# One program for all stages: the last block's softmax beside V's projection and the first two routing tiles

## The edit

The attention stage and the later stages become one program for each engine, in one block. The last block's pairs 0 and 1 are scored at positions 20 and 23 of its own step, within V's projection; pairs 2 and 3 and the weighing of all four stand in steps 0 and 1 of routing. From position 17 on (the hook `early`) the attention of tile 0 is loaded and split, and so are the first three of the seven weight pieces for routing; four pieces get their low part from GpSimd in place of VectorE. ScalarE in place of VectorE copies the last block's weighed values. Memory is placed by hand for that, and two of four staging buffers for the routing weights are left. The diff without changes of indentation, cut to its core (the order is SyncE, GpSimd, ScalarE, VectorE, TensorE from `load_job` on):

```diff
-PAIR_ALONE = [0, 1, 3, 4]
 SUMMED, TURNED, SPLIT, WEIGHED = 1, 2, 3, 5
+PAIR_OWN = (20, 23)
...
-            step(Step(NBLK), False, True, False)
...
+                for i in due_own(n, 0, more):
+                    scores(b, i)
...
-    w_landed = [sem(f"w_landed{i}") for i in range(4)]
+    w_landed = [sem(f"w_landed{i}") for i in range(2)]
...
+    POOL_JOBS = KC // 2
 
-    EARLY = 3
+    def lo_sem(m):
+        if m < POOL_JOBS:
+            return attended["w_lo_pool"], len(ON_POOL) + m + 1
+        return w_lo_made, m - POOL_JOBS + 1
...
+        def load_job(m):
+            if m >= 2:
+                sp.wait_ge(*lo_sem(m - 2))
+            sp.dma_start(staged(m), jobs[m][0].rearrange("(k p) n -> p k n", p=P)).then_inc(w_landed[m % 2], 16)
+        def early(n):
+            if n == QKC + 1:
+                load_attn(Step(0))
+                load_job(0)
+                load_job(1)
+            if n == QKC + 4:
+                load_job(2)
         def first():
-            load(Step(0))
-            sp.dma_start(bo_row[:], b_o.to_broadcast([P, D])).then_inc(row_landed, 16)
-            for m, (source, _, _, _) in enumerate(jobs):
+            load_x(Step(0))
+            load_attn(Step(1))
 
-                sp.wait_ge(w_lo_made, max(m - 3, 0))
-                sp.dma_start(staged(m), source.rearrange("(k p) n -> p k n", p=P)
-                             ).then_inc(w_landed[m % 4], 16)
-                if m == 3:
-                    load(Step(1))
+            sp.wait_ge(attended["wo_lo_made"], KC)
+            sp.dma_start(bo_row[:], b_o.to_broadcast([P, D])).then_inc(row_landed, 16)
+            load_job(3)
+            load_x(Step(1))
+            load_job(4)
+            load_job(5)
...
+        def split_job(m):
+            pool.wait_ge(w_hi_made, m + 1)
+            pool.tensor_scalar(staged(m), staged(m), SCALE, None, ALU.mult).then_inc(attended["w_scaled"], 1)
+            pool.wait_ge(attended["w_scaled"], len(ON_POOL) + m + 1)
+            pool.tensor_tensor(jobs[m][3], staged(m), jobs[m][2], ALU.subtract).then_inc(attended["w_lo_pool"], 1)
+        def early(n):
+            if n in (QKC + 3, QKC + 5, QKC + 7):
+                split_job((n - QKC - 3) // 2)
+        lower, divide = attend[1](pool, early)
...
         def first():
+            divide(LAST, 1)
             pool.wait_ge(bo_made, 1)
             add_bias(Step(0))
+            set_constants()
+            split_job(3)
 
         def step(t, up, down):
-            if not (isinstance(t.times(1), int) and t.base + 1 >= NT):
+            own = t.base + 2 if t.register is None and t.base < 2 else None
+            if own == 3:
+                lower(LAST, own)
+            if own != 3 and not (isinstance(t.times(1), int) and t.base + 1 >= NT):
                 add_bias(t.plus(1))
             deviation(t)
+            if own == 2:
+                lower(LAST, own)
+            if own is not None:
+                divide(LAST, own)
+            if own == 3:
+                add_bias(t.plus(1))
...
+        def early(n):
+            if n in (QKC + 2, QKC + 4, QKC + 7):
+                split_weights([(n - QKC - 2) // 2])
+            if n == QKC + 5:
                 split_attn(Step(0))
+        exps, split_probs, keep_attn = attend[2](act, early)
...
+            exps(LAST, 1)
+            split_probs(LAST, 1)
             act.wait_ge(row_landed, 16)
 
             act.activation(bo_row[:], bo_row[:], ACT.Copy, scale=gates[:, 0:1]).then_inc(bo_made, 1)
-            split_weights(range(0, EARLY))
+            split_weights([3])
...
+        def step_0(t):
+            split_attn(t.plus(1))
+            split_weights([4, 5])
+            keep_attn(LAST, 0)
+            exps(LAST, 2)
+            split_y(t)
+            split_probs(LAST, 2)
+        def step_1(t):
+            split_attn(t.plus(1))
+            keep_attn(LAST, 1)
+            exps(LAST, 3)
+            keep_attn(LAST, 2)
+            score_of(t.plus(-1))
+            split_probs(LAST, 3)
+            gate_hidden(t.plus(-1))
+            keep_attn(LAST, 3)
+            split_y(t)
+            split_weights([6])
...
+        def early(n):
+            if n == QKC + 5:
                 split_attn(Step(0))
-            split_weights(range(0, EARLY))
-            dve.wait_ge(consts_made, 6)
+        maxima, inverses, turn_probs, split_probs = attend[3](dve, early)
...
+            inverses(LAST, 1)
+            turn_probs(LAST, 1)
+            split_probs(LAST, 1)
...
+        def step_0(t):
+            split_attn(t.plus(1))
+            sum_up(t)
+            maxima(LAST, 2)
+            norm(t)
+            inverses(LAST, 2)
+            turn_probs(LAST, 2)
+            split_y(t)
+            split_probs(LAST, 2)
+            split_weights([4, 5])
+        def step_1(t):
+            split_attn(t.plus(1))
+            maxima(LAST, 3)
+            sum_up(t)
+            inverses(LAST, 3)
+            dve.wait_ge(consts_made, 6)
+            route(t.plus(-1))
+            norm(t)
+            turn_probs(LAST, 3)
+            split_probs(LAST, 3)
+            gate_hidden(t.plus(-1))
+            split_y(t)
+            split_weights([6])
...
+            pe.wait_ge(attended["wo_lo_made"], KC)
+            pe.wait_ge(attended["odd_kept"], NBLK * UNITS - 2)
...
             project(t, 0)
+            if t.register is None and t.base == 1:
+                weigh(LAST, 1)
+                scores(LAST, 3)
             if down_it:
                 if not is_held(t.plus(-2)):
...
                 shared_down(t.plus(-2))
             project(t, 1, range(KC // 2, KC)).then_inc(o_made, 1)
+            if t.register is None and t.base < 2:
+                weigh(LAST, 2 * t.base)
+            if t.register is None and t.base == 0:
+                scores(LAST, 2)
             if up_it:
                 gate(t.plus(-1))
                 if not is_held(t.plus(-1)):
                     shared_up(t.plus(-1))
+            if t.register is None and t.base == 1:
+                weigh(LAST, 3)
```

More of the change, by code:

```diff
@@ L104, with due, due_own @@
 EARLY_W = 10
-def due(n, lag, proj):
-    return [i for i, s in enumerate(PAIR if proj else PAIR_ALONE) if s + lag == n]
+def due(n, lag):
+    return [i for i, s in enumerate(PAIR) if s + lag == n]
+def due_own(n, lag, more):
+    return [i for i, s in enumerate(PAIR_OWN) if s + lag == n and not more]
 def unit(n):
@@ L153, in tile_at, with attention_phase @@
     return [slots.index(n)] if n in slots else []
-def attention_phase(nc, persistent, gains, wq_wo, x, ctx_t, w_qkv, b_qkv, b_v, w_o, v_dram, attn_dram):
+def attention_phase(nc, ctx, persistent, gains, wq_wo, x, ctx_t, w_qkv, b_qkv, b_v, w_o, v_dram, attn_dram):
     ident, gates, apart = persistent["ident"], persistent["gates"], persistent["apart"]
-    with ExitStack() as ctx:
-        def sb(name, shape, dt):
-            return ctx.enter_context(nc.sbuf_tensor(name, shape, dt))
-        def ps(name, shape, dt=F32):
[L163 to L210, removed]
@@ new lines, in attention_phase, with sb, sem, weights @@
+    place_at = [PHASE_BASE]
+    def sb(name, shape, dt):
+        at = place_at[0]
+        place_at[0] = (at + prod(shape[1:]) * BYTES[dt] + 31) // 32 * 32
+        return nc.alloc_sbuf_tensor_at(name, shape, dt, offset=at)
+    def sem(name):
+        return ctx.enter_context(nc.semaphore(name))
+    wk_wv = [sb(f"wk_wv_{part}", [P, 2, KC, D], F16) for part in ("hi", "lo")]
+    def weights(i):
+        return [wq_wo[i][:], wk_wv[i][:, 0], wk_wv[i][:, 1]]
+    w_hi, w_lo = weights(0), weights(1)
@@ new lines, in attention_phase @@
+    bias = sb("bias", [P, 2 * KC], F32)
+    x_in = sb("x_in", [P, 2, D], F32)
+    c_in = sb("c_in", [P, KC, BLK], F32)
+    xw = sb("xw", [P, 2, D], F16)
+    xt = sb("xt", [P, 2, KC, BLK], F16)
+    ct_hi = sb("ct_hi", [P, KC, BLK], F16)
+    ct_lo = sb("ct_lo", [P, KC, BLK], F16)
+    qk = [sb(f"qk_{part}", [P, 2, 2, P, H], F16) for part in ("hi", "lo")]
+    whole = sb("whole", [P, WHOLE, 2, P], F32)
+    vt = sb("vt", [P, 2, KC, 2, HD], F16)
+    late = sb("late", [P, 4, D], F32)
+    sc = sb("sc", [P, 2, GROUPS, SQ], F32)
@@ new lines, in attention_phase @@
+    mask = sb("mask", [P, SQ], F32)
+    by_square = sc_t[:, 0, 0:P // SQ, :]
+    stage_w = late
+    values = late[:, 0:2].rearrange("p a d -> p (a d)").bitcast(F16).rearrange(
+        "p (f j x) -> p f j x", f=2, j=P // TOK)
+    probs_t = late[:, 2:4].rearrange("p a d -> p (a d)").bitcast(F16).rearrange(
+        "p (s w j t) -> p s w j t", s=2, w=2, j=GROUPS)
+    with ExitStack() as banks:
+        def ps(name, shape, dt=F32):
+            return banks.enter_context(nc.psum_tensor(name, shape, dt))
@@ new lines, in attention_phase @@
+    w_landed = [sem(f"w_landed{i}") for i in range(4)]
+    wo_hi_made = sem("wo_hi_made")
+    wo_lo_made = sem("wo_lo_made")
+    w_hi_made = sem("w_hi_made")
+    w_lo_made = sem("w_lo_made")
+    bias_landed = sem("bias_landed")
+    bias_v_landed = sem("bias_v_landed")
```

(216 more changed lines are left out.)

1221 lines of the change are left out of this document (543 added, 678 removed).

## The program it belongs to

```python
Q = (q @ Wq.T + bq).reshape(bs, sl, H, HD)      # q = layernorm(x)
K = (k @ Wk.T + bk).reshape(bs, sl, H, HD)      # k = v = ctx
V = (v @ Wv.T + bv).reshape(bs, sl, H, HD)
score = jnp.einsum('bshd,bsgd->bshg', Q, K)
weight = jax.nn.softmax(score, axis=-1)
attn = jnp.einsum('bshg,bsgd->bshd', weight, V).reshape(bs, sl, nf)
x = x + jnp.tanh(g_xattn[0]) * (attn @ Wo.T + bo)
...
# x_flat: layernorm of this x
shared = jax.nn.silu(g_s) * y_s @ w_shared_down  # y_s, g_s: halves of x_flat @ w_shared_up
scores = jax.nn.sigmoid(x_flat @ w_gate)
_, topk_idx = jax.lax.top_k(scores, TOPK)
...
out_r = jnp.einsum('ech,ehd->ecd', h_r, w_down)  # h_r = silu(g_r) * v_r
...
x = x + jnp.tanh(g_ffn[0]) * (shared + routed)
```

## Where the time went without the edit

| | before |
|---|---|
| time, median of 3 runs | 3133.56 us (3131.72 to 3138.19) |
| the profiled execution's own time | 3130.38 us |
| its span | 3128.5 us |
| TensorE (PE) busy | 2984.2 us, 95% |
| VectorE (DVE) busy | 2206.0 us, 71% |
| ScalarE (ACT) busy | 1345.2 us, 43% |
| GpSimd (POOL) busy | 1400.4 us, 45% |

### Profiler output for the unedited kernel

How to read it: one execution, slowest core, us unless ns; L and a number is a source line. 1 busy time by engine, 2 the same in 40 slices (tenths; PEclk the granted TensorE clock), 3 DMA queues, 4 the chain that set the end, 5 groups by cost and what they waited for, 6 DMA issues and landing times.

```text
span 3128.5 us, 62722 instructions
## 1 busy us (share of the span) xinstructions
PE 2984.2 (95%) x21264; PEld 1813.0 (58%) x21264; DVE 2206.0 (71%) x3814; ACT 1345.2 (43%) x2173; POOL 1400.4 (45%) x1326
## 2 busy tenths in 40 slices
PE   6999999999999995999999999999999999999996
PEld 5677777777777762444444445555555555555552
DVE  6677777777777776777777766666666666666663
ACT  5444444444454443111111115555555555555552
POOL 4222222222222212355555664666666666666663
PEclk8999999999999997999999999999999999999998
DMA  6333334333333335444444547999999999999996
GB/s 222 87 87 85 87 92 106 98 86 86 88 87 87 85 92 171 135 136 134 134 134 135 149 150 216 272 276 273 268 280 280 270 280 276 275 284 272 284 274 140
DMA packets 429405, 545.46 MB, mean 174 GB/s; under 512 B 226248, under 2 KB 324552, under 8 KB 429233
## 3 DMA queue, kind: packets, MB, share of 16 engines
q1 hardware_dynamic: 349360, 308.07, 32.9%
q0 software_dynamic: 79872, 235.06, 31.9%
HBM read 340.27 MB, written 203.88 MB: 174 GB/s over the span
## 4 chain that ended last, share of the span: by engine, by line
PE 57%; issue 1%; DVE 1%; DMA 1%; POOL 0%; ACT 0%; POOLq 0%; DVEq 0%; SPq 0%
PE eturn_ps L1950 7%; PE g_ps L1960 4%; PE v_ps L1961 4%; PE v_ps L1960 4%; PE g_ps L1961 4%; PE v_ps L1959 4%; PE g_ps L1959 4%; PE edown_ps L1978 3%; PE edown_ps L1976 3%; PE edown_ps L1977 3%; PE o_ps L1486 3%; PE o_ps L1488 3%; PE o_ps L1487 3%; PE up_ps L1487 2%; PE up_ps L1486 2%; PE up_ps L1488 2%
## 5 line engine op out<-in xcount | busy, mean ns | idle before, releaser
L1746 POOL DMA_INDIRECT out<-outs,target x256 | 402.5, 1572 | 304.8 <-ACT outs L1837 244.2
L1860 DVE TENSOR_TENSOR ext_lo<-eturn_ps,ext_hi 128x1024 f16<-128x1024 f32 x254 | 310.9, 1224 | 255.0 <-ACT ext_hi L1797 251.9
L1712 POOL DMA_INDIRECT rows<-rows_dram,index x256 | 355.6, 1389 | 118.6 <-POOL index L1708 59.9
L1797 ACT ACTIVATE ext_hi<-eturn_ps 128x1024 f16<-128x1024 f32 x254 | 259.8, 1023 | 213.2 <-PE eturn_ps L1950 213.2
L826 PE MATMUL proj_ps<-ct_hi,wk_wv_hi 128*128 128x256 f16 x1024 | 282.5, 276 | 20.1 <-DVE wk_wv_lo L689 9.2
L826 PE MATMUL proj_ps<-xt,wq_wo_hi 128*128 128x256 f16 x1024 | 279.4, 273 | 4.4 <-DVE whole L665 3.2
L827 PE MATMUL proj_ps<-ct_lo,wk_wv_hi 128*128 128x256 f16 x1024 | 282.3, 276 | 0.0
L828 PE MATMUL proj_ps<-ct_hi,wk_wv_lo 128*128 128x256 f16 x1024 | 282.2, 276 | 0.0
L828 PE MATMUL proj_ps<-xt,wq_wo_lo 128*128 128x256 f16 x1024 | 279.1, 273 | 0.0
L827 PE MATMUL proj_ps<-xt,wq_wo_hi 128*128 128x256 f16 x1024 | 279.1, 273 | 0.0
L1837 ACT ACTIVATE outs<-edown_ps,weight 128x512 f32<-128x512 f32 x256 | 175.9, 687 | 234.9 <-PE edown_ps L1978 222.9
(11 more groups left out here) (205 smaller groups left out, 7321.9 us busy)
## 6 DMA issues: line engine op xcount, KB each, us to landing
ew_in<-w_up SPq DMA_DIRECT2D x64, 1024.0 KB, 7.7
ew_in<-w_down SPq DMA_DIRECT2D x64, 512.0 KB, 8.2
x_in<-x SPq DMA_DIRECT2D x16, 1024.0 KB, 6.0
v_dram<-vt SPq DMA_DIRECT2D x64, 256.0 KB, 2.0
late<-v_dram SPq DMA_DIRECT2D x32, 512.0 KB, 7.5
attn_dram<-attn SPq DMA_DIRECT2D x64, 256.0 KB, 2.1
a_in<-attn_dram SPq DMA_DIRECT2D x32, 512.0 KB, 4.1
rx_in<-x SPq DMA_DIRECT2D x32, 512.0 KB, 4.4
```

The source lines that it names most:

```text
L1712: pool.indirect_dma_start(out=rows[par][:, k, :], out_offset=None, in_=rows_dram, in_offset=bass.IndirectOffsetOnAxis(ap=index[:, par, k:k ...
L1746: pool.indirect_dma_start(out=out, out_offset=bass.IndirectOffsetOnAxis(ap=target[:, k:k + 1], axis=0), in_=outs[:, k, :], in_offset=None, ...
L1797: act.activation(xt_hi[e.base % 2][:, :, k * P:(k + 1) * P], turned_ps(e, k), ACT.Copy).then_inc(xt_hi_made, 1)
L1860: dve.tensor_tensor(xt_lo[e.base % 2][:, :, cols], turned_ps(e, k), xt_hi[e.base % 2][:, :, cols], ALU.subtract).then_inc(xt_lo_made, 1)
```

## On the chip

The kernel needs nearly the same time, 0.17% less.

The changed kernel takes 3126.33 us (median of 14 runs, 3122.86 to 3130.73), the kernel before, now over 14 runs, 3131.52 us (3128.67 to 3138.19). The ratio is 0.9983, with a 95% interval of 0.9975 to 0.9991: a gain of 5.2 us, where 24 us were forecast. The profiled execution took 3126.63 us, with a span of 3124.9 us.

A forecast was written before the change was run, and what follows sets the result against it. TensorE was taken to set the pace around the stretch: 74.7 - 30 - 12 - 1.5 = 31 us earlier at tile 0's gate, less 7 behind it, leaves 24; 3133.6 - 24 = 3109 us, between 3096 and 3120.

The forecast's parts named there:

- The direction and the place: V's last matmul to tile 0's gate, 74.7 us: TensorE waits there; output projection moves behind V; 0.94 chance of faster.
- Work for TensorE between V and the first gate: Two projections, 11.8 us for one, plus remaining scores and weighing, counted as 6: a floor of about 30 us.
- V was to grow by 1.5 us: V's projection: estimated to become 1.5 us longer, subtracted from the gain at tile 0's gate.
- the waits before tile 0's gate: V's end to tile 0's gate: 12 us of waits, with GpSimd's weight splits ahead of V's last split.
- The term behind the gate: After tile 0's gate: last pair's weighing stands in VectorE's queue behind routing and norm, 7 us taken off the gain.
- The rival that the forecast named: Mixed queues lock step, GpSimd's splits hold V, each late pair holds a routing tile 15 us: about 3142 us; slower, chance 0.03.

The follow-up runs named there:

- the run with all three edits: Changed kernel, weight work off GpSimd and later on ScalarE, pair 3 ahead of tile 0's routing, bias row, x and attention loaded ahead: 3102.93 us.

## Looking back

### Why the prediction was wrong

**The direction and the place held.** The forecast said that TensorE sets the pace on both sides of the place, from V's last product to the gates of the first two routing tiles, and waits at it, that the output projection would move up behind V, and that what is won there reaches the end. The kernel got faster by 5.2 us, the gate of routing tile 0 came 16.8 us earlier and that of tile 1 6.3 us. Work for TensorE between V and the first gate was put at 30 us; it is the 57.3 us that passed (1183.28 to 1240.54) less 25.1 us of waits, so 32 us. V was to grow by 1.5 us; its last product ended 0.6 us later, with a pair's scores of 0.8 us behind it in both kernels.

**The term that failed is the waits before tile 0's gate: 12 us were forecast, 25.1 us came** (8.0, 2.8, 8.9, 4.4 and 1.0 us in the trace; the kernel before had 41.9 us there). The forecast had seen GpSimd's weight splits (4.9 us each, as they were) in front of V's last split and the bias row's load behind that split's store, but it priced the durations of the work and named no wait of an engine for a weight piece, behind which everything later in that engine's queue stands. One late item held all that stood behind it, and the delay passed on to the next engine. The maximum of pair 0 was there at 1176.75 us and GpSimd subtracted it at 1188.17, because it had waited for ScalarE, which had waited 6.66 us for a weight piece from memory, and then split weights for 5 us. TensorE's wait of 8.0 us hangs on that. The wait of 8.9 us is for the sum of tile 0, whose bias row was loaded behind V's last store, and the 4.4 us are for a copy that stood on ScalarE behind a wait of 11.95 us for another weight piece.

**The term behind the gate was too small as well: 7 us were forecast, 10.5 us came** (16.8 less the 6.3 us by which tile 1's gate is earlier). 8.8 us of that are TensorE's wait for the last pair, which stands in VectorE's queue behind tile 0's routing and tile 1's norm, as the forecast said (3.8 us of it VectorE itself waited for tile 0's score); the weighing itself, which in the kernel before stood ahead of the gate, is another 1.5 us. Half clock behind the wait (matmuls 0.43 us apart, not 0.22) makes the next half projection 7.1 us long in place of 5.2, and the same 1.9 us are saved on tile 0's gate and shared part, which the kernel before ran partly at half clock (8.0 us there, 6.1 now).

**The main cause of the small gain** is that the moved work was put into the other engines' queues ahead of what TensorE needs next, so that TensorE idled for 33.9 us between V and the gate of tile 1, where the forecast allowed 19. Runs that changed only such an order or an engine show it. With the weight splits taken off GpSimd, and two of the pieces loaded and split later, the kernel took 3113.0 us, a gain of 17.4 in place of 5.2. With pair 3's split alone put ahead of tile 0's routing it took 3116.6 us (a gain of 13.9). With the loads of the bias row, of x and of tile 1's attention alone put ahead of V's last store it took 3120.1 us (12.3). With the weight work out of the way on ScalarE too and the other two orders changed, it took 3102.9 us, a gain of 29.4, more than the forecast's 24: the forecast's gain could be had. The order of the queues, and giving the splits to the engine on which they are long, took most of it.

**The rival that the forecast named**, a lock step of the mixed queues that costs 15 us for each late pair and makes the kernel slower, came halfway: the waits are of that kind, but with 33.9 us up to the gate of tile 1 they stay under the 41.9 us of the kernel before.

**What stays open.** In the profiled executions the experts began 6.9 us earlier than before, and the end came 3.6 us earlier. From their first to their last transpose the experts took 1207.3 us before and 1209.8 after, and between 1207.5 and 1212.0 in the six other kernels, whose expert code is the same; one profile of each can't tell a cost of the change from such a spread. What ScalarE's 6.66 us cost by themselves isn't settled either: with them gone in addition to GpSimd's splits the kernel took 3112.6 us, and 3113.0 without that. And what SyncE's queue costs behind tile 0's transpose, whose issue took 4.54 us there with the store of pair 0's values behind it, was not tried.

### What to carry to other kernels

When work moves into a stretch where several engines hand on to each other, follow each engine's queue in program order and ask of every item what it waits for; a sum of durations gives the floor, not the time. Put filler work, and above all a wait for a load, behind what the next engine is waiting for, and give it to the engine on which it is short: the low part of a weight piece took 1.2 us on VectorE and 4.9 us on GpSimd. Order a DMA issuer's queue too: a load without conditions that stands behind a store with one starts as late as the store.

### What the runs showed of the hardware that was not expected

VectorE's operations with two inputs in SBUF stretch while GpSimd adds two tensors. In the run without weight splits on GpSimd and without ScalarE's wait within V, the low part of tile 1's attention took 2.65 us (1205.43 to 1208.08), where GpSimd's addition ended at 1207.00 us; the median of that operation is 1.22 us. With pair 3 ahead of tile 0's routing, pair 3's split took 5.10 us beside two such additions, and 1.73 us in the changed kernel without them. The Trainium skill, page "SBUF — State Buffer", section "SBUF: two separate sides", says that VectorE and GpSimd share a pair of ports under an exclusive lock for a whole instruction, which a VectorE operation with two inputs in SBUF also needs against a GpSimd operation that reads SBUF. The trace agrees: from the end of GpSimd's addition to the end of VectorE's operation is 1.1 us, about its ordinary length. One overlap in the changed kernel doesn't fit a lock for the whole instruction: beside GpSimd's scaling of a weight piece, which has one input and took 2.77 us, the first of VectorE's four subtractions took 1.30 us and the other three 0.43 each, so that VectorE was done at 1195.38 us and GpSimd at 1195.55. Two more runs show the same 1.30 us. GpSimd's spans are rough in a profile, and the reason stays open.

A transpose by DMA of one tile (`yt<-yw`) landed 4.3 us after its issue in the kernel before, 6.6 us after it in the changed one and 10.8 us in the run with all three edits. It was issued 10.9, 8.4 and 6.2 us behind a 2 MB store of zeros in these three, so the closer, the longer. In the kernel before, that store and a 512 KB store of tile 0's rows had both landed by then; in the other two both were still under way. That either of them is the reason was not tried by a run of its own.

Not every wait cost TensorE its clock: behind the wait of 8.0 us TensorE's first nine matmuls of 512 columns started 0.43 us apart (half clock, 1.2 GHz), the later ones 0.22 us; behind the wait of 2.8 us the weighing took 0.86 us, as at full clock.
